# First attention of two: score passes in pairs of heads half a step apart, keys and queries three units ahead

### Which function is being tuned?

```python
# x (4, 256, 256), context (4, 256, 256), mask (4, 256) all true; float32
# block L0: 16 heads of 16, MLP of 1024
q = layer_norm(x) @ q_w; k = ctx @ k_w; v = ctx @ v_w        # (b, h, 256, 16)
scores = where(mask, q @ k.T / sqrt(16), float32_min)
attn = softmax(scores)                                        # over 256 keys
x = x + (attn @ v) @ cproj_w + cproj_b
x = x + gelu_tanh(layer_norm(x) @ fc_w + fc_b) @ proj_w + proj_b
# block L1: two more cross attentions (16 heads of 128, one learned key each), then an MLP
```

### What does the change do?

The four heads of a unit are worked as two pairs, half a step apart. Where TensorE wrote the scores of a whole unit and later the shifted scores of a whole unit, `paired(s, t, pair)` writes in one run of 24 matmuls the scores of one pair of unit s into its two banks and the shifted scores of the other pair of unit t into the other two. In step n it is called as `paired(n+1, n-1, 0)` first, and as `paired(n+1, n, 1)` where `keyed0(n)` stood. `tops` and `exps0` take one pair each, so that there are two of each in a unit; the split of the maxima into high and low part is a function `shifts` of its own. `shifts0(n)` moves from the end of step n-1 to behind the first `paired` of step n, `queries_shifted(n)` with it. Keys and queries are made in step n for unit n+3 in place of n+2 (unit 5 behind the other work of step 2), in four slots in place of three. The first layer norm of batches 2 and 3 comes one step earlier. On VectorE the low parts of keys and queries (`kq0_lo`) and `attended` come behind `tops(n+1, 1)`, `first_norm_lo(1, b)` ahead of it.

```diff
NU = NGROUP * B
-E_SLOTS = 2
+E_SLOTS, KQ0_SLOTS = 2, 4
...
         kq0 = {n: at(n, (11 + 3 * i) * KB, [P, 3, S], f32r) for i, n in enumerate(("k0_hi", "k0_lo", "q0_hi", "q0_lo"))}
-        k0_hi, k0_lo, q0_hi, q0_lo = kq0["k0_hi"], kq0["k0_lo"], kq0["q0_hi"], kq0["q0_lo"]
+        kq0_end = {n: at(n + "_end", int(o * KB), [P, S], f32r) for n, o in (("k0_hi", 98), ("k0_lo", 99), ("q0_hi", 100), ("q0_lo", 43.25))}
         e0 = at("e0", 23 * KB, [P, E_SLOTS, GROUP, QC * S])
...
+        def kq0_rows(name, u):
+            return kq0_end[name][:, :] if u % KQ0_SLOTS == KQ0_SLOTS - 1 else kq0[name][:, u % KQ0_SLOTS, :]
...
+        KQ0_AT = {n: n + 2 if n < 3 else n + 3 for n in range(NU - 3)}
+        KQ0_BEHIND = {2: 5}
+        LN0_AT, LN0_STATS_AT = {1: 1, 4: 2, 8: 3}, {0: 1, 3: 2, 7: 3}
...
             for n in range(STEPS):
-                if n + 2 < NU:
-                    order.append(("kq", n + 2))
+                if n in KQ0_AT:
+                    order.append(("kq", KQ0_AT[n]))
                 if n == NU:
...
                     order.append(("ct", b))
-                if (b := later(n, -3)) is not None:
-                    order.append(("ln0", b))
+                if n in LN0_AT:
+                    order.append(("ln0", LN0_AT[n]))
+                if n in KQ0_BEHIND:
+                    order.append(("kq", KQ0_BEHIND[n]))
                 if (b := later(n, -2)) is not None:
...
                     output_bias(0, range(2))
-                if (b := later(n, -4)) is not None:
+                if (b := LN0_STATS_AT.get(n)) is not None:
                     first_deviations(0, b)
...
-                k, slot = TILE[("kq", u)], u % 3
+                k = TILE[("kq", u)]
                 act.wait_ge(A0.tile, k + 1)
-                for dst, part, name in ((k0_hi, 0, "k0"), (q0_hi, 1, "q0")):
-                    nc.scalar.activation(dst[:, slot, :], halves(k)[:, part, :], ACT.Identity,
+                for dst, part, name in (("k0_hi", 0, "k0"), ("q0_hi", 1, "q0")):
+                    nc.scalar.activation(kq0_rows(dst, u), halves(k)[:, part, :], ACT.Identity,
                                          bias=col(name, u % NGROUP)).then_inc(A0.kq_hi, 1)
-            def exps0(u):
-                act.wait_ge(A0.keyed, u + 1)
+            def exps0(u, pair):
+                two = slice(2 * pair, 2 * pair + 2)
+                act.wait_ge(A0.keyed, 2 * u + pair + 1)
                 if u >= E_SLOTS:
                     act.wait_ge(A0.pv, u - E_SLOTS + 1)
-                nc.scalar.activation(e0[:, u % E_SLOTS, :, :], rows4, ACT.Exp).then_inc(A0.exp, 1)
+                nc.scalar.activation(e0[:, u % E_SLOTS, two, :], rows4[:, two, :], ACT.Exp).then_inc(A0.exp, 1)
...
             for n in range(STEPS):
-                if n + 2 < NU:
-                    kq0_hi(n + 2)
+                if 0 < n < NU:
+                    exps0(n - 1, 1)
+                if n in KQ0_AT:
+                    kq0_hi(KQ0_AT[n])
                 if n == 1:
...
                 if n < NU:
-                    exps0(n)
+                    exps0(n, 0)
+                if n == NU - 1:
+                    exps0(n, 1)
                 if 0 < n < NU:
...
                     context0_hi(b)
-                if (b := later(n, -3)) is not None:
-                    first_norm(0, b)
+                if n in LN0_AT:
+                    first_norm(0, LN0_AT[n])
+                if n in KQ0_BEHIND:
+                    kq0_hi(KQ0_BEHIND[n])
                 if (b := begun(n, 7)) is not None:
...
-                k, slot = TILE[("kq", u)], u % 3
-                g = u % NGROUP
+                k, g = TILE[("kq", u)], u % NGROUP
                 dve.wait_ge(A0.kq_hi, 2 * u + 2)
-                for hi, lo, part, bias in ((k0_hi, k0_lo, 0, k0_lo_bias[:, g:g + 1]), (q0_hi, q0_lo, 1, col("q0", g))):
-                    nc.vector.scalar_tensor_tensor(out=lo[:, slot, :], in0=halves(k)[:, part, :],
-                                                   scalar=bias, in1=hi[:, slot, :].bitcast(f32),
+                for w, part, bias in (("k0", 0, k0_lo_bias[:, g:g + 1]), ("q0", 1, col("q0", g))):
+                    nc.vector.scalar_tensor_tensor(out=kq0_rows(w + "_lo", u), in0=halves(k)[:, part, :],
+                                                   scalar=bias, in1=kq0_rows(w + "_hi", u).bitcast(f32),
                                                    op0=ALU.add, op1=ALU.subtract).then_inc(A0.kq_lo, 1)
...
-            def tops(u):
-                dve.wait_ge(A0.score, u + 1)
+            def tops(u, pair):
+                two = slice(2 * pair, 2 * pair + 2)
+                dve.wait_ge(A0.score, 2 * u + pair + 1)
                 if u >= 2:
                     dve.wait_ge(A0.turned, u - 1)
-                nc.vector.tensor_reduce(shift_rows(u, SHIFT), rows4.rearrange("p j (c k) -> p c j k", c=QC), AX.X, ALU.max,
+                nc.vector.tensor_reduce(shift_rows(u, SHIFT)[:, :, two],
+                                        rows4[:, two, :].rearrange("p j (c k) -> p c j k", c=QC), AX.X, ALU.max,
                                         negate=True).then_inc(A0.top, 1)
-                dve.wait_ge(A0.top, u + 1)
+            def shifts(u):
+                dve.wait_ge(A0.top, 2 * (u + 1))
                 nc.vector.tensor_copy(shift_hi[:, u % 2, :, :], shift_rows(u, SHIFT)).then_inc(A0.top_hi, 1)
...
-                q = q0_hi[:, u % 3, :]
+                q = kq0_rows("q0_hi", u)
                 dve.wait_ge(A0.turned, u + 1)
...
             values0(0, 0)
-            tops(0)
+            for pair in range(2):
+                tops(0, pair)
+            shifts(0)
             kq0_lo(1)
...
                 if n + 1 < NU:
-                    tops(n + 1)
+                    tops(n + 1, 0)
+                if 0 < n < NU:
+                    queries_shifted(n)
                 if 1 < n < NU:
                     contexts0(n - 2)
-                if n + 2 < NU:
-                    kq0_lo(n + 2)
+                if n == NU:
+                    break
+                if (b := begun(n, 7)) is not None:
+                    first_norm_lo(1, b)
+                if n + 1 < NU:
+                    tops(n + 1, 1)
+                if n in KQ0_AT:
+                    kq0_lo(KQ0_AT[n])
+                if n + 1 < NU:
+                    shifts(n + 1)
                 if n == 1:
...
                     context_lo(3)
-                if (b := later(n, -4)) is not None:
+                if (b := begun(n, 6)) is not None:
+                    attended(b)
+                    statistics(1, b)
+                if (b := LN0_STATS_AT.get(n)) is not None:
                     dve.wait_ge(x_loaded[b], 16)
                     statistics(0, b)
-                if n == NU:
-                    break
                 if (b := begun(n, 8)) is not None:
...
                     values0(b, 0)
-                if (b := begun(n, 6)) is not None:
-                    attended(b)
-                    statistics(1, b)
-                if (b := begun(n, 7)) is not None:
-                    first_norm_lo(1, b)
-                if n + 1 < NU:
-                    queries_shifted(n + 1)
                 if (b := begun(n, 5)) is not None:
                     context0_lo(b)
-                if (b := later(n, -4)) is not None:
+                if (b := LN0_STATS_AT.get(n)) is not None:
                     first_normalised(0, b)
...
                     first_normalised(1, b)
-                if (b := later(n, -3)) is not None:
-                    first_norm_lo(0, b)
+                if n in LN0_AT:
+                    first_norm_lo(0, LN0_AT[n])
+                if n in KQ0_BEHIND:
+                    kq0_lo(KQ0_BEHIND[n])
                 if (b := later(n, -2)) is not None:
...
-            def scores0(u):
-                slot = u % 3
-                pe.wait_ge(A0.kq_lo, 2 * (u + 1))
-                if u >= 2:
-                    pe.wait_ge(A0.exp, u - 1)
+            def score_rows(u, c, n, j):
+                q, k = (("q0_hi", "k0_hi"), ("q0_hi", "k0_lo"), ("q0_lo", "k0_hi"))[n]
+                return pe.matmul(rows4[:, j, c * S:(c + 1) * S], kq0_rows(q, u)[head_rows(j), c * P:(c + 1) * P],
+                                 kq0_rows(k, u)[head_rows(j), :], start=n == 0, stop=n == 2)
+            def keyed_rows(u, kc, n, j):
+                k, q = (("k0_hi", "q0_hi"), ("k0_hi", "q0_lo"), ("k0_lo", "q0_hi"))[n]
+                return pe.matmul(rows4[:, j, kc * S:(kc + 1) * S], kq0_rows(k, u)[head_rows(j), kc * P:(kc + 1) * P],
+                                 kq0_rows(q, u)[head_rows(j), :], start=n == 0, stop=n == 2)
+            def first_scores():
+                pe.wait_ge(A0.kq_lo, 2)
                 for c in range(QC):
-                    for n, (q, k) in enumerate(((q0_hi, k0_hi), (q0_hi, k0_lo), (q0_lo, k0_hi))):
+                    for n in range(3):
                         for j in HEADS:
```

(66 more changed lines are left out.)

### Where does the old version spend its time?

How to read it: one execution, slowest core, us unless ns; L and a number is a source line. 1 busy time by engine, 2 the same in 40 slices (tenths; PEclk the granted TensorE clock), 3 DMA queues, 4 the chain that set the end, 5 groups by cost and what they waited for, 6 DMA issues and landing times.

```text
span 867.3 us, 18203 instructions
## 1 busy us (share of the span) xinstructions
PE 814.3 (94%) x6128; PEld 727.4 (84%) x6128; DVE 598.8 (69%) x1169; ACT 532.3 (61%) x1227; POOL 374.4 (43%) x597
## 2 busy tenths in 40 slices
PE   5789988988999999999999899999999999997898
PEld 5667777767899999999999797999999999997688
DVE  5777776365777667776777777776776777767754
ACT  3566464644776676667666666666676676766431
POOL 3462231644453435436354645534354353444600
PEclk9999999999999999999999999999999999999999
DMA  5530001100010001001020100110010010101000
GB/s 171 200 94 2 2 2 38 50 2 0 14 50 20 31 14 50 24 12 48 24 99 13 50 25 13 50 37 26 25 50 25 12 36 24 38 14 37 1 25 25
DMA packets 18073, 31.89 MB, mean 37 GB/s; under 512 B 2513, under 2 KB 6098, under 8 KB 17746
## 3 DMA queue, kind: packets, MB, share of 16 engines
q1 hardware_dynamic: 17138, 26.77, 10.2%
q10 hardware_dynamic: 864, 4.19, 1.4%
HBM read 29.91 MB, written 1.05 MB: 36 GB/s over the span
## 4 chain that ended last, share of the span: by engine, by line
PE 76%; DVE 10%; ACT 4%; issue 4%; SPq 2%; POOL 2%; DMA 1%; DVEq 0%; ACTq 0%; POOLq 0%
PE ps_proj L1446 15%; PE ps_proj L1447 15%; PE ps_proj L1448 15%; PE ps_trans L1471 6%; PE ps_score L1446 4%; PE ps_score L1448 4%; PE ps_score L1447 4%; PE ps_ctx L1446 3%; PE ps_ctx L1447 3%; PE ps_ctx L1448 3%; DVE shift L1133 2%; DVE xn L1011 1%; DVE stats L995 1%; PE ps_score L1571 1%; DMA w_raw<-in_weights 1%
## 5 line engine op out<-in xcount | busy, mean ns | idle before, releaser
L552 POOL TENSOR_SCALAR probs<-probs,rden 128x257 f32<-128x257 f32 x256 | 120.8, 486 | 312.3 <-DVE rden L1032 311.4
L943 ACT ACTIVATE pt_hi<-ps_trans 128x512 fp32r<-128x512 f32 x128 | 76.8, 600 | 74.5 <-PE ps_trans L1471 73.9
L725 ACT ACTIVATE probs<-ps_score,nmax 128x257 f32<-128x257 f32 x256 | 118.4, 472 | 0.9 <-issue 0.8
L1389 DVE TENSOR_TENSOR pt_lo<-ps_trans,pt_hi 128x512 fp32r<-128x512 f32 x128 | 88.2, 689 | 26.0 <-ACT pt_hi L943 25.0
L523 POOL TENSOR_TENSOR w_lo<-w_raw,w_hi 128x512 fp32r<-128x512 f32 x72 | 96.7, 1350 | 16.3 <-ACT w_hi L701 16.3
L1446 PE MATMUL ps_proj<-ht_hi,w_lo 128*128 128x512 f32 (+1 forms) x192 | 79.7, 415 | 9.6 <-DVE ht_lo L1020 4.8
L1026 DVE TENSOR_REDUCE nmax<-ps_score 128x2 f32<-128x514 f32 x128 | 86.6, 677 | 0.0
L1219 DVE SCALAR_TENSOR_TENSOR kt_lo<-ps_proj,cols,kt_hi 128x512 fp32r<-128x512 f32 x64 | 48.0, 751 | 55.5 <-ACT kt_hi L821 55.3
L1219 DVE SCALAR_TENSOR_TENSOR qt_lo<-ps_proj,cols,qt_hi 128x512 fp32r<-128x512 f32 x64 | 48.0, 750 | 52.3 <-ACT qt_hi L821 52.3
L821 ACT ACTIVATE qt_hi<-ps_proj,cols 128x512 fp32r<-128x512 f32 x64 | 44.2, 691 | 56.4 <-PE ps_proj L1448 53.0
L821 ACT ACTIVATE kt_hi<-ps_proj,cols 128x512 fp32r<-128x512 f32 x64 | 44.1, 690 | 55.5 <-PE ps_proj L1448 54.5
(11 more groups left out here) (194 smaller groups left out, 2556.1 us busy)
## 6 DMA issues: line engine op xcount, KB each, us to landing
w_raw<-in_weights SPq DMA_DIRECT2D x86, 256.0 KB, 2.8
x_sb<-in_x SPq DMA_DIRECT2D x4, 256.0 KB, 3.2
ct_raw<-in_ctxt SPq DMA_DIRECT2D x4, 256.0 KB, 3.6
vrow<-in_vrows ACTq DMA_DIRECT2D x1, 1024.0 KB, 5.1
vtmp<-in_vrows ACTq DMA_DIRECT2D x1, 1024.0 KB, 7.8
vrow<-in_vrows ACTq DMA_DIRECT2D x1, 768.0 KB, 3.9
xn<-in_vrows ACTq DMA_DIRECT2D x1, 768.0 KB, 5.8
rows<-in_rows SPq DMA_DIRECT2D x1, 640.0 KB, 6.0
```

The source lines that it names most:

```text
L552: last = nc.gpsimd.tensor_scalar(e, e, rden[:, slot, c:c + 1], 1.0, ALU.mult, ALU.mult)
L725: last = nc.scalar.activation(probs[:, slot, c, 0:KEYS1], score_banks(n, KEYS1)[:, c, :], ACT.Exp, bias=nmax[:, slot, c:c + 1], accum_out= ...
L943: nc.scalar.activation(pt_hi[:, n % 2, :], ps_trans[:, :], ACT.Copy).then_inc(A1.pt_hi, 1)
L1389: nc.vector.tensor_tensor(pt_lo[:, n % 2, :], ps_trans[:, :], pt_hi[:, n % 2, :].bitcast(f32), ALU.subtract).then_inc(A1.pt_lo, 1)
```

### How long did it take before?

| what | value |
|---|---|
| time, median of 3 (lowest to highest) | 871.47 us (870.33 to 874.87) |
| profiled execution: its own time / span | 869.07 us / 867.3 us |
| mean granted TensorE clock | 0.994 |
| TensorE matmul (PE), busy | 814.3 us, 94% |
| VectorE (DVE), busy | 598.8 us, 69% |
| ScalarE (ACT), busy | 532.3 us, 61% |
| GpSimd (POOL), busy | 374.4 us, 43% |

### Faster or slower?

Change in run time: +1.6%.

| | time, median (lowest to highest) |
|---|---|
| before | 870.9 us (867.21 to 874.87) |
| after | 884.01 us (882.84 to 884.96) |

The ratio is 1.0157, with a 95% interval of 1.0131 to 1.0182: 13 us slower. The profiled execution of the changed kernel has a span of 883.1 us, a mean granted clock of 0.988, and PE busy for 817.2 us.

What follows compares the result with a forecast made beforehand. The prediction took TensorE to bound the kernel, in the first attention too. From 871.5 us it took off 6 us of waits and added 3 us for late low parts and layer norm: 868.5 us, range 862.0 to 875.0.

Steps and rivals of the forecast that it cites:

- TensorE is the bound, and at most 13.3 us can be won in the loop: First attention, 40 to 160 us of the span: TensorE busy 106.7 of 120 us, so at most 13.3 us to win.
- A paired run costs what the run before cost: TensorE: no matmul taken away; a `paired` run has the 24 matmuls of the run it replaces, four row groups side by side.
- Some 6 of 8.4 us of waits for maxima and exponential go: TensorE's waits before shifted scores (6.5 us, maxima) and before scores (1.9 us, exponential): some 6 us expected to go.
- The low parts come late where a batch tile claims their bank, in two or three of nine places, near 1 us each: VectorE's `kq0_lo` behind second maxima: `claim` waits after `paired` in steps 5, 7, 8 of a batch; about 2.1 us, half covered.
- nine exposed places as the worst case (877 us): All nine claims and late layer norms exposed, about 1.2 us each, some 12 against 6 won; slower by over 0.5%: chance 0.22.
- The late layer norm costs 1 us or so: `attended`, starting the second layer norm, comes later: 1 us or so where no projection hides it; with the claims, 3 us back.

### Why was the prediction wrong?

The prediction was 868.5 us, 0.3% less than before, in a range of 862 to 875; measured were 884.0 us, 1.6% more (ratio 1.0157).

**The main cause.** In VectorE's fixed order the low parts of keys and queries stand behind the maxima of the second pair of heads, whose scores TensorE writes only after the step's batch work. TensorE's next tile but one claims the bank that those low parts read, and waited for them at nine places, 1.13 to 1.43 us each, 10.8 us in all. With these two instructions alone put ahead of the maxima, the changed kernel took 877.6 in place of 884.0 us (ratios to before 1.0063 and 1.0157), and none of the nine waits was left.

**The second cause.** On ScalarE the exponential of a second pair now falls into the next step, and so behind whatever the step before ends with. In step 1 that was two weight conversions that wait for a load: TensorE stood 3.6 us, and a lead of 2.5 us over the kernel before was gone. With these two conversions alone moved, that wait was gone and the changed kernel took 880.1 us, a gain that isn't clear of the noise by itself (ratio 1.0130, interval 1.0102 to 1.0157). With both moves, and the residual addition and statistics of the second layer norm also ahead of the maxima, it took 868.7 us (ratio to before 0.9992, interval 0.9977 to 1.0007). The same without the conversions' move took 876.8 us (ratio 1.0065, interval 1.0032 to 1.0098), so there the move's gain is clear. To within that noise these places in two engines' orders are the whole loss in the kernel's time.

By the ratios the conversions are worth 2.3 us with the changed order and 6.4 us with the mended one; the intervals are too wide to call that difference shown. The traces show what could make one: with the mended order TensorE gets to this wait 1.2 us earlier (35.1 us against 36.3), and the conversions could start 0.5 us later (38.06 us against 37.58), so that it waited 5.3 us in place of 3.6.

Point by point:

- *TensorE is the bound, and at most 13.3 us can be won in the loop.* Right as a bound on the gain. No bound was put on the loss.
- *A paired run costs what the run before cost.* Right: where the clock is full, a run lasts 0.98 us from its first start to its last end, before (126.20 to 127.18 us) and after (99.81 to 100.79 us).
- *Some 6 of 8.4 us of waits for maxima and exponential go.* The part for the maxima was right: 6.5 us became 0.8 us, since a pair's maxima take 1.22 us against 2.28 us. The part for the exponential was wrong: 1.9 us became 3.6 us.
- *The low parts come late where a batch tile claims their bank, in two or three of nine places, near 1 us each.* This is the step that failed. The mechanism was named, and nine exposed places as the worst case (877 us), but the size was set by a hope that other work would hide it. It was 10.8 us at nine places. That both counts are nine is luck. Named were steps 5, 7 and 8 of a batch, which in the first three batches are steps 5, 7, 8, 9, 11, 12, 13, 15 and 16 of the loop. The last three make no keys and queries, and the waits in steps 1, 6 and 10, before the transposes of a first layer norm and the second half of a batch's values, were not named. The sum at one place was already clear from the rows: about 2.1 us of VectorE work behind the end of a run, against 1.0 us of `contexts0` on TensorE, leaves 1.1 us bare wherever the next tile claims that bank, since in a fixed order nothing else stands between.
- *The late layer norm costs 1 us or so.* The last norm's transposes waited 2.4 us (0.7 us before). With the residual addition and statistics put ahead, beside the low parts, that wait went, but the time fell by only 0.7 us more, inside the noise.
- *Not in the sum at all:* the exponential behind the loads (3.6 us); the shifted queries, which now stand behind a pair's maxima and a layer norm and made paired runs wait 6.5 us; and the clock. From 36 us to the end of the loop's work TensorE was granted half speed (1.2 GHz) in one short stretch before, and in three after. Those three begin at 40.4, 57.5 and 166.7 us, 0.3 to 0.7 us behind the ends of the waits of 3.6, 2.2 and 2.4 us; the one before began at 154.2 us, 0.9 us behind two waits of 0.9 and 0.7 us. Over the same work the busy time rose from 110.15 to 113.58 us. Where the wait of step 2 was taken away by moving the conversions, the clock from 40 to 44 us rose from 0.57 to 1.00, on the changed kernel as on the one with the mended order; for the other two stretches the cause is argued from their place alone.
- *The three units ahead* were taken as free. With pairs no cost of them shows (undone, the changed kernel took 886.0 us). Alone, without pairs, they cost 4 us on the kernel before, with 2.1 us more waits for maxima and new ones of 2.0 us for the exponential and 1.5 us for the second residual addition; why pairs take that cost away is open.

What of the 6 us that the pairs were to win? With both orders mended the kernel is level with the one before, though its waits for maxima fell to 2.6 us and for the exponential to 0.6 us. Waits for shifted queries (3.3 us), for transposes (1.9 us) and unexplained ones ("issue", 5.8 us against 2.4) stand in their place. Over the work for which the kernel before took 123.39 us and the changed one 137.12, it takes 125.50 us (36.53 to 162.03 us of the span): 11.6 of the 13.7 us are back, and the change still costs 2.1 us there (one profiled execution of each). It is level because it begins that work at 36.53 us in place of 40.10. Splitting a stage in two hid one latency and laid bare others of about the same size.

### What carries over to other kernels?

When work is split in halves and shifted by half a step, list for each engine what stands in its fixed order behind the new waits, above all instructions that free a buffer: here two of 0.48 us each, moved behind a wait, cost as much as the whole split was to win (6.5 us by the medians, against 6). For each such place, subtract what the releasing chain takes from what the waiting engine has to do in between, and take the difference at every place where it is positive, not at a few. Keep instructions that wait for a load out of the way of those on which the busiest engine waits in the next step.

### What did the runs show of the hardware?

Two tiny VectorE instructions (128x8, usually 0.17 us) took 2.06 and 2.27 us in the kernel with the pairs, two units ahead and VectorE's order mended, each ending as one of two GpSimd additions of 128x1024 ended. VectorE first, then GpSimd (two instructions in one row, 4.64 us together):

```profile
64.14 2.06 DVE L1157 CAST shift_hi<-shift 128x8 fp32r<-128x8 f32 x1
66.24 2.27 DVE L1159 TENSOR_TENSOR shift<-shift,shift_hi 128x8 f32<-128x8 f32 x1
68.42 0.41 DVE L1128 COPY v<-ps_proj 128x256 f32<-128x256 f32 x1
```

```profile
63.83 4.64 POOL L569 TENSOR_TENSOR vrow<-vrow,vtmp 128x1024 f32<-128x1024 f32 x2
```

The copy behind them frees a bank, and TensorE waited 4.5 us for it. The Trainium skill, "SBUF — State Buffer", section "SBUF: two separate sides", describes a port pair of SBUF that VectorE and GpSimd share as an exclusive lock: a VectorE instruction in a two-port mode, or one with two SBUF inputs against a GpSimd instruction that reads SBUF, can't run beside GpSimd's, and whichever starts first holds the pair for its whole instruction. This trace agrees for the subtraction (second row), which has two SBUF inputs, starts 0.1 us behind GpSimd's second addition (66.14 us) and ends with it. The cast (first row) has one input and also ends with GpSimd's addition; whether it ran in a two-port mode the trace doesn't show. The copy in the third row, which reads PSUM, took its usual 0.41 us, but GpSimd was done by then, so it says nothing. Where such a collision falls differs between the kernels: the longest of these subtractions took 1.21 us before the change, 2.24 us after it and 2.29 us with only keys and queries three units ahead, so it isn't a cost of the pairs as such.
